# From attention to experts: choice by counting, x2 begun from the bank, rows by GpSimd

### What does this kernel compute?

```python
def block(x, adj, W_seq, a1, a2, W_out, b_out, Wg, W1, W2, W3):
    # graph attention, 16 heads of 32
    seq = (layernorm(x) @ W_seq).reshape(N, H, DH)
    s = leaky_relu(score1[:, :, None] + score2[:, None, :], 0.2) + (1 - adj) * MASK
    hidden = einsum('hij,jhd->ihd', softmax(s), seq).reshape(N, D) @ W_out + b_out
    x = x + elu(hidden)                       # x2 below
    # experts: 8 of 1024 hidden, the best 2 for each token
    xn = layernorm(x)
    top, idx = top_k(xn @ Wg.T, 2)            # equal scores: the lower index first
    gates = sum(one_hot(idx, 8) * softmax(top)[..., None], -2)
    h = silu(xn @ W1[e].T) * (xn @ W2[e].T)   # for each expert e
    return x + sum_e gates[:, e] * (h @ W3[e].T)
```

### What was edited?

`x2` adds the positive part of the projection (from the bank) to the residual first and the exponential's part after it; ScalarE's exponential now waits for that first read. The choice compares all 8 scores with all 8 (differences, with a term for ties), counts those ahead of each, and takes the counts below 2. Rows `xn` are written by GpSimd, and ScalarE writes `xn_hi` directly from `acc`. One-hots of the first two experts come before the low parts of the rows; the low parts are made in two halves; PE gathers all high parts first. The gates are worked out after `Xe_low(1)`. ScalarE's exponential of the gates, then both `Xe_high`, then the load of Silu's table. Three of five `keep_running` matmul calls here are gone.

```diff
-            for k in range(RT):
-                x2(k)
+            x2()
             second_norm()
             select()
-            xn_lows()
             take_places()
             one_hot(0)
             one_hot(1)
+            xn_low(0)
+            look_for_crowd()
+            xn_low(1)
+            gap_to_first()
+            Xe_low(0)
+            Xe_low(1)
             make_gates()
-            look_for_crowd()
             split_lo(4)
-            Xe_low(0)
             split_lo(5)
-            Xe_low(1)
...
             def x2():
                 dve.wait_ge(less_one, 1)
+                for k in range(RT):
+                    dve.wait_ge(proj_ready, k + 1)
+                    nc.vector.scalar_tensor_tensor(acc[:, k, :], bank[2 + k][:], 0.0, acc[:, k, :],
+                                                   ALU.max, ALU.add).then_inc(above_ok, 1)
+                for k in range(RT):
+                    dve.wait_ge(ez_ok, k + 1)
+                    dve.wait_ge(above_ok, k + 1)
+                    nc.vector.scalar_tensor_tensor(acc[:, k, :], ez[:, k, :], 1.0, acc[:, k, :],
+                                                   ALU.min, ALU.add).then_inc(x2_ok, 1)
...
             def select():
+                dve.wait_ge(tie_ok, 2)
                 dve.wait_ge(sc_ready, 1)
                 gstep(nc.vector.tensor_copy(sc[:], bank[6][:, 0:RT * E].rearrange("p (t e) -> p t e", e=E)))
+                gstep(nc.vector.tensor_tensor(above[:], sc[:].unsqueeze(2).broadcast_to([P, RT, E, E]),
+                                              sc[:].unsqueeze(3).broadcast_to([P, RT, E, E]), ALU.subtract))
+                gstep(nc.vector.tensor_tensor(above[:], above[:], tie[:].unsqueeze(1).broadcast_to([P, RT, E, E]), ALU.is_ge))
+                gstep(nc.vector.tensor_reduce(ahead[:], above[:], axis=AX.X, op=ALU.add))
+                gstep(nc.vector.tensor_scalar(sel_bf[:], ahead[:], 2.0, None, ALU.is_lt))
+                gstep(nc.vector.tensor_scalar(sel[:], ahead[:], 2.0, None, ALU.is_lt))
+                gstep(nc.vector.tensor_scalar(eq2[:], ahead[:], 1.0, None, ALU.is_equal))
                 gstep(nc.vector.tensor_reduce(top[:, 0, :], sc[:], axis=AX.X, op=ALU.max))
-                for r, eq in ((0, eq1), (1, eq2)):
-                    ... # is_equal, mult by rank, max, is_equal; after the first also mask and max
-                gstep(nc.vector.tensor_tensor(sel_bf[:], eq1[:], eq2[:], ALU.add))
...
         @block.gpsimd
-            pool.wait_ge(x2_ok, 2 * RT - 1)
+            pool.wait_ge(x2_ok, RT)
             split_lo(3)
             pool.wait_ge(var_ok, 1)
             nc.gpsimd.tensor_tensor(rs[:, 1, :], rs[:, 0, :], minus_half[:, 0:RT], ALU.pow).then_inc(rs_ok, 1)
+            pool.wait_ge(xn_ok, XN_ALL)
+            for k in range(RT):
+                nc.gpsimd.tensor_scalar(xn[:, k, :], acc[:, k, :], rs[:, 3, k:k + 1], rs[:, 4, k:k + 1],
+                                        ALU.mult, ALU.add).then_inc(xn_done, 1)
             pool.wait_ge(gate_dve, PLACED)
...
         @block.scalar
             for k in range(RT):
-                act.wait_ge(proj_ready, k + 1)
+                act.wait_ge(above_ok, k + 1)
                 nc.scalar.activation(ez[:, k, :], bank[2 + k][:], ACT.Exp).then_inc(ez_ok, 1)
...
             for k in range(RT):
-                nc.scalar.activation(xn[:, k, :], acc[:, k, :], ACT.Identity, scale=rs[:, 3, k:k + 1],
-                                     bias=rs[:, 4, k:k + 1]).then_inc(xn_done, 1)
-                act.wait_ge(xn_done, k + 1)
-                nc.scalar.copy(xn_hi[:, k, :], xn[:, k, :]).then_inc(xn_hi_ok, 1)
+                nc.scalar.activation(xn_hi[:, k, :], acc[:, k, :], ACT.Identity, scale=rs[:, 3, k:k + 1],
+                                     bias=rs[:, 4, k:k + 1]).then_inc(xn_hi_ok, 1)
+            split_hi(6)
             act.wait_ge(gate_dve, GATE_EXP)
-            nc.scalar.activation(top[:, 2, :], top[:, 2, :], ACT.Exp).then_inc(gate_exp, 1)
-            nc.scalar.activation(act_s[:, 0, 0:1], minus_one[:, 0:1], ACT.Silu)
-            split_hi(6)
+            for k in range(RT):
+                nc.scalar.activation(top[:, 2, k:k + 1], top[:, 2, k:k + 1], ACT.Exp, scale=rs[:, 3, k:k + 1]).then_inc(gate_exp, 1)
             Xe_high(0)
+            Xe_high(1)
+            nc.scalar.activation(bst[:, 0, 0:1], minus_half[:, 0:1], ACT.Silu)
             split_hi(7)
-            Xe_high(1)
...
         @block.tensor
+            def gather_first():
+                pe.wait_ge(xn_hi_ok, RT)
+                pe.wait_ge(oh_ok, RT * EPG)
+                for i, part in enumerate((xn_hi, xn_lo)):
+                    for n in range(2):
+                        if i == 1:
+                            pe.wait_ge(xn_lo_ok, n + 1)
+                        ... # the same products for half n, into rows_bank(n)
+                        if i == 1:
+                            last.then_inc(Xe_ready, 1)
...
-            keep_running(3)
+            keep_running(1)
             count_places()
-            keep_running(2)
-            gather(0)
-            gather(1)
+            keep_running(1)
+            gather_first()
```

More of the change, by code:

```diff
@@ L44 @@
 BIG = float(2 ** 60)
+TINY = 2.0 ** -126
 TWO8 = 0x40
@@ L111, in build @@
         minus_half = keep("minus_half", [P, NT], F32)
-        minus_one = keep("minus_one", [P, QT], F32)
         val_B = keep("val_B", [P, NT, H], F32)
@@ L172, in build @@
         sc = keep("sc", [P, RT, E], F32, S)
+        tie = keep("tie", [P, E, E], F32, S)
+        above = keep("above", [P, RT, E, E], F32, S)
+        ahead = keep("ahead", [P, RT, E], F32, S)
         eq1 = keep("eq1", [P, RT, E], F32, S)
@@ L202, in build @@
         uv = keep("uv", [P, NT, H, PARTS * Q2], BF16)
-        rank = keep("rank", [P, E], F32)
         S = ExitStack()
@@ L255, in build @@
         const_ok = sem("const_ok")
-        rank_ok = sem("rank_ok")
+        tie_ok = sem("tie_ok")
         su_dve = sem("su_dve")
@@ L313, in build @@
         ez_ok = sem("ez_ok")
+        above_ok = sem("above_ok")
         x2_ok = sem("x2_ok")
@@ L362, in build @@
         XN_ALL = 2 * RT + 4
[L363 to L366, removed]
+        SEL = 5
+        SELECTED = 8
+        PLACED = 11
+        GATE_EXP = 14
+        GATED = 23
         V32 = lambda ap: ap.bitcast(I32)
@@ L683, in split_lo, with x2 @@
                     nc.vector.tensor_tensor(dl, raw_at(u)[:, WUP:], dh.bitcast(F32), ALU.subtract).then_inc(dn_lo_dve, 1)
-            def x2(k):
+            def x2():
                 dve.wait_ge(less_one, 1)
[L688 to L691, removed]
+                for k in range(RT):
[7 more added lines that the diff above has]
+                                                   ALU.min, ALU.add).then_inc(x2_ok, 1)
             def second_norm():
-                dve.wait_ge(x2_ok, 2 * RT)
                 for k in range(RT):
+                    dve.wait_ge(x2_ok, k + 1)
                     nc.vector.bn_stats(bst[:, k, :], acc[:, k, :]).then_inc(xn_ok, 1)
@@ L731, in select @@
             def select():
-                dve.wait_ge(rank_ok, E)
-                rk = rank[:].unsqueeze(1).broadcast_to([P, RT, E])
+                dve.wait_ge(tie_ok, 2)
                 dve.wait_ge(sc_ready, 1)
                 gstep(nc.vector.tensor_copy(sc[:], bank[6][:, 0:RT * E].rearrange("p (t e) -> p t e", e=E)))
-                gstep(nc.vector.tensor_reduce(top[:, 0, :], sc[:], axis=AX.X, op=ALU.max))
-                for r, eq in ((0, eq1), (1, eq2)):
[L739 to L745, removed]
@@ L746, in select @@
-                gstep(nc.vector.tensor_tensor(sel_bf[:], eq1[:], eq2[:], ALU.add))
-                assert G[0] == SEL, G[0]
-                gstep(nc.vector.tensor_tensor(sel[:], eq1[:], eq2[:], ALU.add))
+                gstep(nc.vector.tensor_tensor(above[:], sc[:].unsqueeze(2).broadcast_to([P, RT, E, E]),
+                                              sc[:].unsqueeze(3).broadcast_to([P, RT, E, E]), ALU.subtract))
+                gstep(nc.vector.tensor_tensor(above[:], above[:], tie[:].unsqueeze(1).broadcast_to([P, RT, E, E]), ALU.is_ge))
@@ new lines, in select @@
+                gstep(nc.vector.tensor_reduce(ahead[:], above[:], axis=AX.X, op=ALU.add))
+                gstep(nc.vector.tensor_scalar(sel_bf[:], ahead[:], 2.0, None, ALU.is_lt))
+                assert G[0] == SEL, G[0]
+                gstep(nc.vector.tensor_scalar(sel[:], ahead[:], 2.0, None, ALU.is_lt))
+                gstep(nc.vector.tensor_scalar(eq2[:], ahead[:], 1.0, None, ALU.is_equal))
+                gstep(nc.vector.tensor_reduce(top[:, 0, :], sc[:], axis=AX.X, op=ALU.max))
+                assert G[0] == SELECTED, G[0]
@@ L749, in select, with gap_to_first @@
+            def gap_to_first():
+                gstep(nc.vector.tensor_tensor(sc[:], sc[:], eq2[:], ALU.mult))
+                gstep(nc.vector.tensor_reduce(top[:, 1, :], sc[:], axis=AX.X, op=ALU.add))
```

(40 more changed lines are left out.)

### What did one profiled run look like?

How to read it: one execution, slowest core, us unless ns; L and a number is a source line. 1 busy time by engine, 2 the same in 40 slices (tenths; PEclk the granted TensorE clock), 3 DMA queues, 4 the chain that set the end, 5 groups by cost and what they waited for, 6 DMA issues and landing times.

```text
span 359.1 us, 6130 instructions; the slowest of 8 cores (356.2 to 359.1 us)
## 1 busy us (share of the span) xinstructions
PE 340.3 (95%) x2158; PEld 282.5 (79%) x2158; DVE 302.5 (84%) x524; ACT 259.0 (72%) x491; POOL 121.8 (34%) x143
## 2 busy tenths in 40 slices
PE   7999999999999699999987899999999999999993
PEld 7897689999988478886654688888888888888882
DVE  2877469999999998588979799969899999989842
ACT  1735148998978999998286578768787969788820
POOL 1251105789577988888324800000000000000000
PEclk9987999999999989999989999999999999999998
DMA  6967100001000007920770999969999999999201
GB/s 171 299 133 45 47 3 0 2 0 16 20 19 25 15 16 208 232 92 0 230 297 0 333 289 322 345 216 313 332 331 335 300 332 313 333 321 321 98 0 66
DMA packets 18133, 60.78 MB, mean 169 GB/s; under 512 B 4257, under 2 KB 6321, under 8 KB 18098
## 3 DMA queue, kind: packets, MB, share of 16 engines
q1 hardware_dynamic: 15986, 59.81, 51.1%
q0 software_dynamic: 2112, 0.52, 2.7%
HBM read 61.36 MB, written 0.54 MB: 172 GB/s over the span
## 4 chain that ended last, share of the span: by engine, by line
PE 81%; DVE 8%; DMA 4%; issue 3%; POOL 2%; ACT 1%; SPq 1%; DVEq 0%; POOLq 0%
PE bank L1329 12%; PE bank L1330 12%; PE bank L1331 12%; PE bank L1387 10%; PE bank L1402 5%; PE bank L1363 4%; PE bank L1364 4%; PE bank L1365 4%; DMA xall<-x 4%; PE bank L1495 2%; DVE oh L790 2%; POOL mask L1069 2%; PE bank L1468 2%; PE bank L1604 1%; PE bank L1418 1%
## 5 line engine op out<-in xcount | busy, mean ns | idle before, releaser
L680 DVE TENSOR_TENSOR up_lo<-w_raw,up_hi 128x1024 fp32r<-128x1024 f32 x62 | 78.2, 1263 | 4.1 <-ACT up_hi L1150 3.7
L1069 POOL TENSOR_SCALAR mask<-s_bc,s_big 128x256 uint8<-128x256 f32 x90 | 74.0, 822 | 16.8 <-PE bank L1387 9.8
L1134 ACT ACTIVATE mask<-s_bc,s_neg 128x256 fp8e5<-128x256 f32 x166 | 69.9, 497 | 4.6 <-PE bank L1387 4.6
L1150 ACT CAST up_hi<-w_raw 128x1024 fp32r<-128x1024 f32 x64 | 67.7, 1057 | 3.8 <-PE bank L1331 3.8
L1387 PE MATMUL bank<-uv,mask 128*128 128x198 bf16 x512 | 54.4, 251 | 3.8 <-DVE sums L632 2.9
L1387 PEld LDWEIGHTS bank<-uv,mask 128*128 128x128 fp8e5 x512 | 45.4, 98 | 14.5 <-DVE sums L632 3.7
L1329 PE MATMUL bank<-up_hi,Xe_hi 128*128 128x512 f32 x128 | 50.9, 398 | 2.1 <-DVE Xe_lo L797 2.1
L1331 PE MATMUL bank<-up_hi,Xe_lo 128*128 128x512 f32 x128 | 50.4, 394 | 0.0
L1330 PE MATMUL bank<-up_lo,Xe_hi 128*128 128x512 f32 x128 | 50.2, 392 | 0.0
L626 DVE SCALAR_TENSOR_TENSOR mask<-mask,adj 128x256 int32<-128x256 int32 x64 | 33.1, 534 | 8.6 <-POOL mask L1069 7.5
L1151 ACT CAST dn_hi<-w_raw 128x512 fp32r<-128x512 f32 x64 | 40.0, 626 | 0.0
(11 more groups left out here) (205 smaller groups left out, 673.5 us busy)
## 6 DMA issues: line engine op xcount, KB each, us to landing
w_raw<-ffn_w SPq DMA_DIRECT2D x64, 768.0 KB, 6.8
xall<-x SPq DMA_DIRECT2D x4, 512.0 KB, 7.5
xall<-x SPq DMA_DIRECT2D x2, 1024.0 KB, 15.8
s_bc<-s_rows SPq DMA_DIRECT2D x16, 128.0 KB, 3.1
w_seqT<-W_seqT SPq DMA_DIRECT2D x1, 1024.0 KB, 11.8
w_out<-W_out SPq DMA_DIRECT2D x1, 1024.0 KB
adj<-adjT POOLq DMA_DIRECT2D x4, 128.0 KB, 7.4
acc<-x SPq DMA_DIRECT2D x1, 512.0 KB
```

What stands on the lines that cost most here:

```text
L680: nc.vector.tensor_tensor(ul, raw_at(u)[:, 0:WUP], uh.bitcast(F32), ALU.subtract).then_inc(up_lo_ok, 1)
L1069: last = nc.gpsimd.tensor_scalar(mask[:, n % RING, k, :].bitcast(U8), s1_bc[:, h % S1_RING, :], BIG, s2_big[:, BJ * b + k, h:h + 1], ALU.m ...
L1134: last = nc.scalar.activation(mask[:, n % RING, k, :], s1_bc[:, h % S1_RING, :], ACT.Identity, scale=-1.0, bias=s2_neg[:, BJ * b + k, h:h ...
L1150: nc.scalar.copy(uh, raw_at(u)[:, 0:WUP]).then_inc(up_hi_ok, 1)
```

### What were the times without the change?

| | before |
|---|---|
| time, median of runs | 361.25 us (lowest 360.46) |
| profiled execution, its own time | 360.89 us |
| its span, slowest core (core 4) | 359.1 us |
| spans of the 8 cores | 356.2 to 359.1 us |
| mean granted TensorE clock | 0.977 to 0.987 |
| PE / DVE / ACT / POOL busy | 95% / 84% / 72% / 34% |
| PE busy, 185 to 195.5 us of core 4 | 8.58 of 10.5 us, clock 0.84 |
| PE busy, 225 to 345 us of core 4 | all of it, clock 1.00 |

### What did the forecast say?

The prediction took PE, busy from 225 to 345 us, as the bound, so only the experts' start could move. About 2.1 us at pair_up(0)'s end became 2.2 off 361.25: predicted 359.0 us, range 356.8 to 361.4.

### What happened to the run time?

The edit cost 1.1% of the run time.

The changed kernel took 364.31 us (median; lowest 364.01) against 360.86 us for the kernel before on the same chip (361.25 when the forecast was made, with a run less): ratio 1.0106, 95% interval 1.0078 to 1.0134. That is within 2%, but it is slower where I had forecast 2.2 us faster, and outside my range. One of the four runs of each kernel was slow (399.56 and 404.21 us); the medians count it, and the ratio leaves it out.

A forecast was written before the change was run, and what follows sets the result against it.

The forecast's parts named there:

- The shape of the path: PE is busy throughout from 225 to 345 us, so only the experts' start can move; the rest follows as a block.
- x2 and the statistics end about 0.4 us earlier: Ahead of the choice of experts: x2 and the statistics were to finish about 0.4 us earlier.
- The choice by counting takes 1.4 us instead of 2.67: From the scores' copy to the end of sel_bf: five steps, estimated 1.4 us instead of 2.67, 1.2 saved.
- GpSimd needs 1.57 us for each row tile and holds the one-hots until 188.7: Two row tiles, 3.1 us from about 185.5, hold selection and one-hots until about 188.7; they end near 190.3, not 191.60.
- pair_up(0), the first pair, starts 1.0 us earlier: After low halves, gap, exponentials and Xe_high, pair_up(0) was to start near 194.5, 1.0 us earlier than 195.52.
- Its second half no longer waits behind a split: another 1.1 us: Inside pair_up(0): its second half, which began at 197.65, no longer waits behind a weight split, another 1.1 us gained.
- Some is lost as the gates come later, beside a busy GpSimd: Gates and splits 4 and 5 come later beside busy GpSimd, losing some of the 1.1 us; no size given.
- GpSimd's earlier splits may remove the wait of 0.9 us for product(1): GpSimd's own splits start 2 us earlier, which may remove the 0.9 us wait behind the stalled one-hots.
- The strongest way to the other side: fewer keep_running calls, and the clock stays low: Clock stays 0.50 through gather (about 1 us) and pair_up(0) (2.8 us): about 362.5 us, within 2%; no separate chance given.

### Why was the prediction wrong?

**The main cause.** In the changed kernel GpSimd starts to split the weights of units 4 to 7 before the gates are worked out, and VectorE's small gate steps stall behind it. Five steps that take 0.83 us together when GpSimd is quiet took 6.96 us. The matmul that needs the gates came 22.6 us after the last projection instead of 19.7, PE stood idle for 1.96 us and then ran the next pair partly at half the clock, and the first down product was 3.4 us late. With the gates alone moved back ahead, the kernel took 361.18 us, 1.0026 of before instead of 1.0106. With GpSimd writing zeros where it had subtracted, it took 358.58 us, 0.995 of before, and the steps 0.17 us each, also those that ran beside GpSimd: the sign of the change turns on these splits.

**The shape of the path**, a start of the experts that moves and a rest that follows as a block, was right: the whole difference stood at their first down product (+3.4 us, +3.3 at the last). Also right was that x2 and the statistics end about 0.4 us earlier: the copy of the scores began 6.0 us after the last projection, before 6.4.

**The choice by counting takes 1.4 us instead of 2.67.** It took 2.16 (185.50 to 187.66). The two comparisons of 128 numbers took 0.65 and 0.74 us, beside GpSimd writing the normalised rows, where the estimate left about a third of a microsecond for each. No run has them without GpSimd, so whether they were held is not shown.

**GpSimd needs 1.57 us for each row tile and holds the one-hots until 188.7.** Wrong, to the change's favour: both tiles took 1.54 us together and were done before the one-hots, which started 2.1 us earlier than before and took 1.11 us. I had priced it by a row from another stage that had run at half that pace.

**pair_up(0), the first pair, starts 1.0 us earlier.** It started at 16.0 us after the projection, against 16.1. Of the 2.1 us of the one-hots, 1.4 went into the two stalled steps ahead of ScalarE's exponential (1.25 and 0.98 us), which now stands ahead of both Xe_high: with GpSimd held until after the gates, pair_up(0) started at 14.6, 1.5 us earlier than before. There Xe_high waited for the gather, which at half the clock took 3.2 us (3.4 in the changed kernel) against 2.1 before; what the full clock would have given was not tried.

**Its second half no longer waits behind a split: another 1.1 us.** The wait went, and was worth 0.8: pair_up(0) took 2.8 us instead of 3.6 where its clock was full, with GpSimd held. In the changed kernel it took 4.6 at the low clock, but ahead of the wait for the gates, which would have grown by what a faster pair saved.

**Some is lost as the gates come later, beside a busy GpSimd.** This is the step that failed. The sum counts 1.0 and 1.1 us in full, 2.1, so this loss stood in it at nothing. What the runs showed in its place is 6.1 us more in five small steps, 1.96 us of waiting on PE and the half clock behind it. I had in hand that the same one-hots took 1.11 us alone and 5.32 beside GpSimd, used it for the one-hots, and left the gates at "some". Applied to nine gate steps and the two ahead of them it would have given several microseconds (an estimate), on the path of a matmul that stands between pair_up(0) and pair_up(1) in PE's order.

**GpSimd's earlier splits may remove the wait of 0.9 us for product(1).** The wait was gone, but in part by luck: the late gates had moved the second one-hots on VectorE from 20.7 to 25.1 us, and GpSimd, which started 3.1 us earlier, ended at 21.8. So they took 1.11 us and not 5.32. With the gates moved back ahead they took 6.94 and PE waited 2.85.

**The strongest way to the other side: fewer keep_running calls, and the clock stays low.** The clock did stay low, and by itself it was not the reason. (Its price was also added up short: 2.8 and 1 us on a forecast of 359.05 give 362.85, not 362.5.) The kernel before with only those calls taken out took 360.37 us, 1.0005 of before, with the gather at 0.50 of the clock. Filling PE's wait ahead of pair_up(0) in the changed kernel brought that pair to the full clock and the wait for the gates from 1.96 to 3.69 us; the time stayed at 364.0. The half clock of pair_up(1), 1.4 to 1.5 us, does lie on the path; it followed PE's idle time and was not separated by a run of its own.

**What a partial remedy taught.** Holding GpSimd until the gates were written cured the gates and cost the same time elsewhere (363.79 us): the subtracting splits take 10.7 to 11.8 us wherever they lie, and the next one-hots, 1.11 us of work, took 6.89 and made PE wait 4.39 us.

The Trainium skill's page "SBUF — State Buffer", section "Who interferes with whom", states that VectorE and GpSimd share one pair of ports, that the one that starts first holds it for its whole instruction, and that on VectorE an instruction with two SBUF inputs meets only a GpSimd instruction that reads SBUF, not one that only writes. By that rule each stalled step with two SBUF inputs ends with GpSimd's instruction; the trace agrees, to 0.03 or 0.04 us in the three whose ends can be read from the rows, and the run with zeros shows the other half, 0.17 us beside a memset. A step with one SBUF input and a constant was held just so (1.27 us, to 0.03 us).

### What carries over to other kernels?

A change of order on one engine also changes what another engine runs beside it. When a semaphore that releases GpSimd's long elementwise work moves ahead of a chain of small VectorE steps, price those steps by the length of a GpSimd instruction and not by their own size. Before delaying the long work to clear one chain, look for the next VectorE work that it will meet.

### What did the runs show of the hardware?

A VectorE step on 16 numbers took up to 2.28 us beside a GpSimd subtraction, and a comparison of 16 numbers with one SBUF operand and a constant 1.27 us. A read from PSUM with one SBUF operand (0.69 us) and a reduction of 16 numbers (0.17 us) were not held, and beside a GpSimd memset the same small steps took 0.16 and 0.17 us. Larger steps paid less in proportion: two splits of 1024 numbers took 3.46 us beside GpSimd and 2.36 without. GpSimd paid too: 4.56 us for two splits of 512 numbers that start beside VectorE's, against 1.25 to 1.27 us for one alone. GpSimd's multiply and add with one SBUF tensor took 0.77 us for 512 numbers, its subtraction of two 1.27.
